# A transformer stage in one pipelined loop: q ahead of k, weights in six transfers, and one operation moved to another engine

## The chip, the core and the metric

The kernel runs on one core of a Trainium2 chip. The core has five engines with an instruction queue each: TensorE (PE; matrix products, and PEld, its weight loads), VectorE (DVE), ScalarE (ACT), GpSimd (POOL) and SyncE (SP, which here issues every DMA). They meet through semaphores: an instruction can wait until a semaphore has reached a count. SBUF is the working memory of 128 partitions; PSUM holds the results of TensorE in eight banks of 128 x 512 float32.

The metric is the time of one execution on the device, in microseconds (us). The kernel before took 2060.15 us, the median of 3 runs (2057.97 to 2062.15).

## What is computed

The reference has a first mixing stage, a stack of six transformer layers (DEPTH = 6), and a last stage of gated linear attention with experts. The change touches the six layers alone. Each takes x of 4 sequences of 512 tokens and 128 channels, shifts half of the channels by one token, and runs attention with 16 heads of 64 in windows of 32 tokens, and then a gated feed-forward part:

```python
def attn_layer(x, Wqkv, qs, ksc, Wo):
    q, k, v = jnp.split(x @ Wqkv, 3, -1)            # 128 -> 3 x 1024, then 16 heads of 64
    q = l2norm(q) * qs
    k = l2norm(k) * ksc
    q = q * cos * scale + rotate_half(q) * sin * scale
    k = k * cos * inv + rotate_half(k) * sin * inv
    out = local_attention(q, k, v)                  # windows of 32, looking 32 back; softmax
    return out @ Wo

def ffn_layer(x, g, bln, W1, b1, W2, b2):
    xn = (x - mu) / jnp.sqrt(var + 1e-05) * g + bln
    a, gate = jnp.split(xn @ W1 + b1, 2, -1)        # 341 columns each
    return a * jax.nn.gelu(gate, approximate=False) @ W2 + b2

for i in range(DEPTH):
    x = attn_layer(shift_tokens(x), Wqkv[i], ...) + x
    x = ffn_layer(shift_tokens(x), ln_g[i], ...) + x
```

## The kernel before

**Rows and units.** Everything lies channels by tokens: 128 partitions are the channels, 512 columns one sequence. A *row* is one sequence in one layer, so there are 24 rows (n = 4 x layer + b). A row has 8 *units* (u = 0 to 7), two for each of four groups of four heads; pi counts the groups over all rows, un the units. One loop runs over the units, from FIRST to LAST, and each engine has its own copy of it. In each pass an engine does its piece of several units at once: the scores of unit un, the turn and the attended values of unit un - 1, the projection of the q or k that is needed three to four units later (number i = un + 4; `i // 2` is the group, `i % 2` says which of the two), the norms of the one before it. The feed-forward part of row n - 1 is spread over the units of row n (`row_work`).

**TensorE** in a pass: `scores` (64 small products and a mask), `turn` (four transposes of the probabilities, into bank 6), `project` (six products of q or k), `norms`, `values` (six products of half the width), then what `row_work` has for this unit, then `attend` (32 products, into bank 6), and in unit 2 the feed-forward row's `mean`, in unit 5 its third `gate`. A product with float32 operands of 512 columns shows as two instructions (passes). In units 0, 1, 4, 5 and 7 the feed-forward part or the output projection adds six of them, in unit 6 four, in units 2 and 3 two.

**ACT** in a pass: `turned_out` (L903, after the turn), `square_first` (L874), `exponent` (L897), `rnorm` (L884 and L886), `square_second` (L879), `values_out` (L892; frees bank 4, which the next `values` and the third gate write), `heads_out` (L909; the attended values out of bank 6, which the next `turn` writes). In even units `values_out` waits for `attend` of the same pass, since it overwrites the values that these products read. In unit 6 `gelu` stands at the head of the pass: a table load (L923), three activations (L927) and a load of the old table (L929).

**DVE** in a pass: `maximum` (L1231, L1234), `rotation_second` (L1206 twice), `sums` (L1239, L1241), `scale` (L1225), `rotation_first` (L1206 twice). Then `row_work`: in unit 1 the residual (L1251), in unit 4 `result` (L1265, the feed-forward sum) and `normed_row` (L1256 a multiply, L1259 gain and bias), in units 6 and 7 `gated`. `rotation_second` waits for POOL's `rotate` of the unit before, since both use the buffer t4; `project` waits for `rotation_first`.

**POOL** in a pass: `normalise` (L1451), `square_sum` (L1436), `rotate` (L1446 and L1447, into the buffer qst or kst), and the splitting of the next layer's weights in the last row of a layer.

**SP** issues the transfers in the order of its loop. `place` (after `scale`) moves k out of kst with four transfers of 128 KB (L313), or q out of qst with eight of 64 KB (L318), into the layout that `scores` reads. `rotate` of the next q or k waits until the last one has left its buffer. `shift_row` (L337, L338; unit 1) moves the feed-forward row, after the residual. `shift_values` (L322, L323; odd units) waits for `values_out`. `load_weights` comes last: L291 is the next layer's Wqkv, L297 this layer's W1, both in unit 0 of a layer's second row.

The order of work is thus written out by hand, engine by engine; nothing reorders it.

## Time and profile before

| | |
|---|---|
| median of 3 runs | 2060.15 us |
| the profiled execution | 2059.06 us |
| its span, first to last instruction | 2057.2 us |
| granted clock of TensorE, mean | 0.968 |
| PE busy | 1838.6 us (89%) |
| DVE busy | 1598.7 us (78%) |
| ACT busy | 1344.9 us (65%) |
| POOL busy | 1235.1 us (60%) |
| the units' loop, first to last scores | from 191.3 us to some 1769 us |

The stretch that the change touches is the loop of 192 units. In it PE is busy 90% or more of nearly every slice. Such a share says that TensorE's waits are short; it doesn't say what they are. For that the reader needs the list of waits, and stretches cut at the same place of each row or unit, which can be compared with one another. A wait is put down to what released it: "PE bank L534 <- ACT arena L909" is time in which TensorE's turn stood still until ACT's copy of L909 was done.

### The profile page before, as it was taken

What the parts mean: (1) busy time and instruction counts of PE and PEld (TensorE: products, weight loads), DVE (VectorE), ACT (ScalarE), POOL (GpSimd) and SP (SyncE); (2) the same over time, 40 slices, a digit from 0 to 9 for tenths busy, and PEclk for the clock granted to TensorE, in tenths of its full rate; (3) what the DMA queues carried; (4) which work ended last, traced back from release to release, by engine and by line L of the source; (5) the groups of instructions that cost most, each with busy time, mean ns of one, the idle gap of its engine ahead of it and who ended that gap; (6) DMA issues with size and microseconds to landing.
All of it is one profiled execution on the core that took longest, in us unless ns stands there. A gap on an engine that the chain in (4) does not pass through costs nothing.

```text
span 2057.2 us, 59103 instructions
## 1 busy us (share of the span) xinstructions
PE 1838.6 (89%) x23984; PEld 1238.7 (60%) x24176; DVE 1598.7 (78%) x2353; ACT 1344.9 (65%) x2323; POOL 1235.1 (60%) x1085
## 2 busy tenths in 40 slices
PE   6176889999899999999999999989999999789997
PEld 2034666666666666666666666666666666426774
DVE  3745878888788887888878888878888888348997
ACT  4344777777677776777667767776777767464444
POOL 1764656775556865658755677556776665103764
PEclk9679999999999999999999999999999999999999
DMA  4002454444544445443453444444444444110000
GB/s 126 0 0 55 111 134 104 104 102 109 137 107 99 101 121 135 108 107 97 119 141 95 99 108 107 128 113 107 108 108 111 108 109 100 46 48 0 1 1 21
DMA packets 110937, 187.12 MB, mean 91 GB/s; under 512 B 25678, under 2 KB 43724, under 8 KB 109772
## 3 DMA queue, kind: packets, MB, share of 16 engines
q1 hardware_dynamic: 110668, 183.32, 35.7%
q8 instruction: 195, 3.19, 0.7%
q14 instruction: 74, 0.61, 0.1%
HBM read 21.76 MB, written 1.05 MB: 11 GB/s over the span
## 4 chain that ended last, share of the span: by engine, by line
PE 39%; DVE 19%; ACT 18%; issue 10%; POOL 9%; DMA 3%; SPq 2%; DVEq 0%; ACTq 0%; POOLq 0%
DVE arena L1206 7%; PE bank L562 6%; DVE arena L1225 4%; PE bank L551 4%; POOL arena L1446 3%; POOL arena L1447 3%; PE bank L495 3%; PE bank L522 2%; PE bank L730 2%; PE bank L720 2%; PE bank L534 2%; ACT arena L903 2%; ACT arena L884 2%; DMA arena<-xres 2%; PE bank L470 2%
## 5 line engine op out<-in xcount | busy, mean ns | idle before, releaser
L1206 DVE SCALAR_TENSOR_TENSOR arena<-bank,arena 128x512 f32<-128x512 f32 x768 | 539.3, 744 | 111.2 <-POOL arena L1447 60.4
L1451 POOL TENSOR_TENSOR arena<-arena 128x512 f32<-128x512 f32 x192 | 200.6, 1045 | 501.9 <-DVE arena L1241 501.9
L903 ACT ACTIVATE arena<-bank 64x512 f32<-64x512 f32 x384 | 227.4, 592 | 124.1 <-PE bank L534 121.3
L1446 POOL TENSOR_TENSOR arena<-arena 128x512 f32<-128x512 f32 x192 | 247.2, 1287 | 51.7 <-DVE arena L1206 39.2
L551 PEld LDWEIGHTS bank<-arena 128*64 128x64 f32 x6144 | 194.7, 138 | 128.0 <-issue 122.1
L1447 POOL TENSOR_TENSOR arena<-arena 128x512 f32<-128x512 f32 x192 | 256.2, 1334 | 0.0
L1436 POOL TENSOR_TENSOR arena<-arena 128x512 f32<-128x512 f32 x192 | 245.7, 1280 | 10.4 <-ACT arena L879 10.4
L1225 DVE SCALAR_TENSOR_TENSOR arena<-bank,arena 128x1024 f32<-128x1024 f32 x192 | 232.1, 1209 | 16.5 <-ACT bank L886 11.8
L522 PE MATMUL bank<-arena 128*32 128x64 f32 x12288 | 215.2, 223 | 11.3 <-DMA arena<-arena 11.3
L551 PE MATMUL bank<-arena 128*64 128x64 f32 x6144 | 221.2, 225 | 1.1 <-ACT arena L903 1.1
L522 PEld LDWEIGHTS bank<-arena 128*32 128x32 f32 x12288 | 184.5, 111 | 60.9 <-issue 52.1
L1231 DVE TENSOR_REDUCE arena<-bank 128x8 f32<-128x512 f32 x192 | 132.0, 687 | 105.0 <-remote 104.6
L495 PE MATMUL bank<-arena,blocks_s 128*128 128x512 f32 x384 | 196.8, 594 | 0.0
L470 PE MATMUL bank<-xs_hi,wq_hi 128*128 128x512 f32 x384 | 168.8, 439 | 29.6 <-DVE arena L1206 28.0
L892 ACT ACTIVATE arena<-bank 128x512 f32<-128x512 f32 x192 | 113.7, 592 | 112.0 <-PE bank L551 111.9
L473 PE MATMUL bank<-wq_hi,xs_hi 128*128 128x256 f32 x384 | 185.3, 482 | 0.0
L562 PE MATMUL bank<-arena 128*128 128x512 f32 x384 | 176.6, 592 | 0.7 <-ACT arena L909 0.7
L909 ACT ACTIVATE arena<-bank 128x512 f32<-128x512 f32 x192 | 114.3, 595 | 84.4 <-PE bank L551 84.1
L534 PE MATMUL bank<-ident_s,arena 128*128 128x128 f32 x768 | 118.1, 277 | 50.6 <-ACT arena L909 26.9
L1239 DVE TENSOR_REDUCE arena<-arena 128x8 f32<-128x512 f32 x192 | 130.0, 677 | 40.6 <-ACT arena L897 40.6
L472 PE MATMUL bank<-xs_lo,wq_hi 128*128 128x512 f32 x384 | 152.4, 397 | 0.0
L471 PE MATMUL bank<-xs_hi,wq_lo 128*128 128x512 f32 x384 | 152.0, 396 | 0.0
(243 smaller groups left out, 3746.9 us busy)
## 6 DMA issues: line engine op xcount, KB each, us to landing
arena<-arena SPq DMA_DIRECT2D x384, 128.0 KB
arena<-arena SPq DMA_DIRECT2D x768, 64.0 KB, 2.0
arena<-arena SPq DMA_DIRECT2D x96, 384.0 KB, 3.6
arena<-in_wqkv SPq DMA_DIRECT2D x6, 1536.0 KB, 8.2
arena<-arena SPq DMA_DIRECT2D x96, 96.0 KB, 3.5
arena<-in_wo SPq DMA_DIRECT2D x6, 512.0 KB, 4.9
xraw<-xres SPq DMA_DIRECT2D x24, 128.0 KB, 3.2
arena<-xres SPq DMA_DIRECT2D x24, 128.0 KB, 2.6
```

The costliest lines, as they stand in the source:

```text
L470: pe.matmul(o, w_at(wq_hi), hi, start=True, stop=False)
L495: pe.matmul(bank[2][:, :], blocks_s[:, :], sqs[:, i % 2, :], start=True, stop=True).then_inc(p["n2_mm"], 1)
L522: pe.matmul(bank[5][WIN * hd:WIN * hd + WIN, at_:at_ + 64], qbd[:, pi % 2, hd // 2, hd % 2, t0:t0 + WIN], kb[:, pi % 2, hd // 2, t0:t0 + 2 ...
L551: mm = pe.matmul(o[:, j // 2, :, j % 2, :], vb[:, pi % 2, 1 - j % 2, 2 * hf + j // 2, DH * hd:DH * hd + DH], pts[:, j, :, WIN * hd:WIN * h ...
L562: mm = pe.matmul(bank[3][:, :], wo_s[:, k, :], ot[:, k, :], start=(k == 0), stop=(k == 7))
L903: ins = act.activation(pts[rows, :, k, :], bank[6][rows, :].rearrange("p (j c) -> p j c", j=4), ACT.Copy)
L1206: return dve.scalar_tensor_tensor(t4[:, o, :], bank[a][:, :], lp[:, i // 2 // GROUPS // B, gain:gain + 1], rot_s[:, at_ + t, :], ALU.mult, ...
L1225: dve.scalar_tensor_tensor(turned, bank[2][:, None, :].to_broadcast([128, 2, T]), RN_MAX, turned, ALU.min, ALU.mult).then_inc(p["scale_dve ...
L1436: pool.tensor_tensor(sqs[:, i % 2, :], sqb[:, i % 2, 0, :], sqb[:, i % 2, 1, :], ALU.add).then_inc(p["sqadd"], 1)
L1446: pool.tensor_tensor(dst[:, 0, :], t4[:, 0, :], t4[:, 1, :], ALU.subtract)
L1447: pool.tensor_tensor(dst[:, 1, :], t4[:, 2, :], t4[:, 3, :], ALU.add).then_inc(p["rotadd"], 1)
L1451: pool.tensor_tensor(probs[:, un % 2], probs[:, un % 2], rc[:, un % 2, :, None].to_broadcast([128, UW, 2 * WIN]), ALU.mult) \
```

## The change

The order of TensorE's work is the same. Seven things differ:

1. q stands ahead of k (K, Q = 1, 0): q has the even numbers i, k the odd ones.
2. `place` is cut in two halves (pairs of heads); in unit 1 the row's two transfers (`shift_row`) stand between q's two halves.
3. Wqkv comes in six transfers of 512 columns (256 KB), one at the end of each of the units 2 to 7 of a layer's second row; W1 moves from unit 0 to unit 1.
4. GELU's table is loaded in unit 5, between `values_out` and `square_second`; the other load stays behind the three activations in unit 6.
5. On ACT, in odd units `values_out` comes ahead of `square_second`; in even units it goes behind `heads_out`.
6. The feed-forward row's gain and bias go from DVE to POOL (`gained_row`, behind `rotate` in unit 4).
7. On DVE in unit 4 the multiply stands ahead of `result`.

```diff
-K, Q = 0, 1
+K, Q = 1, 0
+QKV_CUTS = 6
...
-            def load_qkv(layer):
-                sp.dma_start(wraw, wqkv[layer, :, :]).then_inc(wqkv_in, 16)
+            def load_qkv(layer, cut):
+                cols = slice(cut * (3 * INNER // QKV_CUTS), (cut + 1) * (3 * INNER // QKV_CUTS))
+                sp.dma_start(wraw[:, cols], wqkv[layer, :, cols]).then_inc(wqkv_in, 16)
...
-                if b == 1 and u == 0 and layer + 1 < DEPTH:
+                if b == 1 and 8 - QKV_CUTS <= u and layer + 1 < DEPTH:
                     need(sp, p["split"], piece(layer, 3, V))
-                    load_qkv(layer + 1)
+                    load_qkv(layer + 1, u - 8 + QKV_CUTS)
...
-                if b == 1 and u == 0 and 0 < layer < DEPTH:
+                if b == 1 and u == 1 and 0 < layer < DEPTH:
                     need(sp, p["fa_mm"], 3 * (n - 1))
                     load_w1(layer)
...
                 if 0 <= i - 1 < 2 * NG:
-                    place(i - 1)
+                    place(i - 1, 0)
                 if u == 1 and 0 <= n - 1 < ROWS:
                     shift_row(n - 1)
+                if 0 <= i - 1 < 2 * NG:
+                    place(i - 1, 1)
...
             def gelu(m):
-                act.preload_act_table_set("gelu_and_others")
...
-                act.preload_act_table_set("natural_log_exp_and_others")
...
                 if u == 6:
                     gelu(m)
+                    act.preload_act_table_set("natural_log_exp_and_others")
...
                     rnorm(i - 1)
+                if un % 2 and 0 <= pi + 1 < NG:
+                    values_out(pi + 1, 1)
+                if u == 5 and 0 <= n - 1 < ROWS:
+                    act.preload_act_table_set("gelu_and_others")
                 if 0 <= i < 2 * NG:
                     square_second(i)
-                if 0 <= pi + 1 < NG:
-                    values_out(pi + 1, un % 2)
                 if 0 <= un - 1 < NU:
                     heads_out(un - 1)
+                if un % 2 == 0 and 0 <= pi + 1 < NG:
+                    values_out(pi + 1, 0)
...
             def normed_row(m):
-                layer = m // B
                 need(dve, p["frs_act"], m + 1)
                 dve.tensor_tensor(fxc, fxc, frs, ALU.mult).then_inc(p["fmul_dve"], 1)
-                need(dve, p["fmul_dve"], m + 1)
-                need(dve, p["fa_mm"], 3 * m)
-                dve.tensor_scalar(xh, fxc, lp[:, layer, L_G:L_G + 1], lp[:, layer, L_B:L_B + 1], ALU.mult, ALU.add) \
-                   .then_inc(p["xh_dve"], 1)
...
+                if u == 4 and 0 <= m < ROWS:
+                    normed_row(m)
                 if u == 4 and 0 <= m - 1 < ROWS:
                     result(m - 1)
...
-                if u == 4:
-                    normed_row(m)
...
+            def gained_row(m):
+                layer = m // B
+                need(pool, p["fmul_dve"], m + 1)
+                need(pool, p["fa_mm"], 3 * m)
+                pool.tensor_scalar(xh, fxc, lp[:, layer, L_G:L_G + 1], lp[:, layer, L_B:L_B + 1], ALU.mult, ALU.add) \
+                    .then_inc(p["xh_pool"], 1)
...
                     rotate(i)
+                if u == 4 and 0 <= n - 1 < ROWS:
+                    gained_row(n - 1)
```

Three places show what this does to the queues. The first is ACT's queue in units 5 and 6 of a row, before; the names are the kernel's semaphores that each instruction waits for:

```order
L897 ACTIVATE arena<-arena 128x512 [waits sub_dve]
L884 ACTIVATE arena<-bank,consts 128x512 [waits n2_mm]
L886 ACTIVATE bank<-arena,consts 128x512 [waits log_act]
L879 ACTIVATE arena<-bank 128x512 [waits rot_second]
L892 ACTIVATE arena<-bank 128x512 [waits pv_mm,v_mm]
L909 ACTIVATE arena<-bank 128x2x256 [waits pv_mm]
L923 ACT_TABLE_LOAD
L927 ACTIVATE arena<-bank,arena 128x512 [waits hh_dve,fg_mm] x2
L927 ACTIVATE arena<-bank,arena 85x512 [waits hh_dve,fg_mm]
L929 ACT_TABLE_LOAD
L903 ACTIVATE arena<-bank 64x4x128 [waits t_mm]
```

The same place of the changed kernel, whose lines have other numbers (L902 is the exponent, L897 the values' copy, L884 the second square, L914 the attended copy, L931 GELU):

```order
L902 ACTIVATE arena<-arena 128x512 [waits sub_dve]
L889 ACTIVATE arena<-bank,consts 128x512 [waits n2_mm]
L891 ACTIVATE bank<-arena,consts 128x512 [waits log_act]
L897 ACTIVATE arena<-bank 128x512 [waits pv_mm,v_mm]
L961 ACT_TABLE_LOAD
L884 ACTIVATE arena<-bank 128x512 [waits rot_second]
L914 ACTIVATE arena<-bank 128x2x256 [waits pv_mm]
L931 ACTIVATE arena<-bank,arena 128x512 [waits hh_dve,fg_mm] x2
L931 ACTIVATE arena<-bank,arena 85x512 [waits hh_dve,fg_mm]
L944 ACT_TABLE_LOAD
L908 ACTIVATE arena<-bank 64x4x128 [waits t_mm]
```

The values' copy has moved up by one place, and the first table load from behind the attended copy to ahead of the second square.

The second place is SP's queue in a row in which weights are loaded, from unit 0's transfers to those of unit 2, before (L318 is q, L313 is k, L337 and L338 the row, L322 and L323 the values):

```order
L318 DMA arena<-arena 32x512 [waits scale_dve]
L318 DMA arena<-arena 32x512 x7
L291 DMA arena<-in_wqkv 128x3072 [waits split]
L297 DMA arena<-in_w 128x682 [waits fa_mm]
L313 DMA arena<-arena 64x512 [waits scale_dve]
L313 DMA arena<-arena 64x512 x3
L337 DMA arena<-xres 64x512 [waits resid_dve,fxc_dve]
L338 DMA arena<-xres 64x511
L322 DMA arena<-arena 96x1024 [waits v_out]
L323 DMA arena<-arena 32x768
L318 DMA arena<-arena 32x512 [waits scale_dve]
L318 DMA arena<-arena 32x512 x7
```

And after, in the same kind of row, from unit 1's transfers to the end of unit 2 (L320 is q, L315 k, L339 and L340 the row, L300 W1, L294 one sixth of Wqkv):

```order
L320 DMA arena<-arena 32x512 [waits scale_dve]
L320 DMA arena<-arena 32x512 x3
L339 DMA arena<-xres 64x512 [waits resid_dve,fxc_dve]
L340 DMA arena<-xres 64x511
L320 DMA arena<-arena 32x512 [waits scale_dve]
L320 DMA arena<-arena 32x512 x3
L324 DMA arena<-arena 96x1024 [waits v_out]
L325 DMA arena<-arena 32x768
L300 DMA arena<-in_w 128x682 [waits fa_mm]
L315 DMA arena<-arena 64x512 [waits scale_dve]
L315 DMA arena<-arena 64x512
L294 DMA arena<-in_wqkv 128x512 [waits split]
```

Both weight transfers have moved behind the row's, and the big one is now a sixth of itself and stands behind k's (of which two issues more stand ahead of it, which are not repeated here).

The third place is POOL's queue in unit 4 and the beginning of unit 5, after (L1452 and L1453 are `rotate`, L1465 is the new `gained_row`, L1457 `normalise`, L1442 `square_sum`):

```order
L1457 TENSOR_TENSOR arena<-arena 128x512 [waits rec_dve]
L1442 TENSOR_TENSOR arena<-arena 128x512 [waits n2_mm,sq_act]
L1452 TENSOR_TENSOR arena<-arena 128x512 [waits q_in,rot_dve]
L1453 TENSOR_TENSOR arena<-arena 128x512
L1465 TENSOR_SCALAR arena<-arena 128x512 [waits fa_mm,fmul_dve]
L1457 TENSOR_TENSOR arena<-arena 128x512 [waits rec_dve]
```

Before, nothing stood between the rotation and the next `normalise`, and the rotation of an even unit was one of k; now it is one of q, which waits for q's eight transfers (q_in).

## Rows read from the trace of the kernel before

**Rows 1.** TensorE's waits: engine, line <- releaser: total us, times, longest

```profile
PE bank L470 <- DVE arena L1206: 28.0, 40, 4.8
PE bank L534 <- ACT arena L909: 26.9, 68, 0.8
PE bank L569 <- DMA arena<-xres: 20.0, 6, 4.1
...
PE bank L522 <- DMA arena<-arena: 11.3, 19, 1.6
```

**Rows 2.** Units 0, 1, 5, 7: length, engines' busy times, clock, DMA, GB/s

```profile
1253.56:1261.95 8.39, 8.23 (x124) 5.71 (x122) 7.29 (x11) 4.71 (x8) 6.88 (x8) 1.00 0.65 162
1261.95:1270.54 8.59, 8.28 (x125) 5.73 (x122) 6.42 (x10) 5.68 (x10) 6.13 (x7) 1.00 0.29 66
...
1293.09:1302.13 9.04, 8.49 (x124) 5.55 (x121) 8.93 (x13) 6.82 (x12) 5.07 (x5) 1.00 0.26 62
...
1309.68:1319.09 9.41, 8.53 (x125) 5.70 (x122) 9.27 (x14) 6.14 (x11) 6.35 (x6) 1.00 0.25 58
```

**Rows 3.** Stretches, whole rows: first with weight loads, an ordinary one, last

```profile
251.60:319.60 68.00, 61.69 (x949) 43.71 (x955) 53.82 (x81) 48.17 (x81) 41.06 (x35) 0.97 0.49 124
...
1253.56:1319.09 65.53, 62.57 (x955) 43.77 (x959) 54.77 (x81) 48.04 (x81) 42.95 (x38) 1.00 0.45 112
1319.09:1389.83 70.74, 64.21 (x954) 44.61 (x959) 55.04 (x81) 48.22 (x81) 40.10 (x34) 0.98 0.50 126
```

**Rows 4.** Timeline of DVE, units 4 to 5: start, us, instruction

```profile
1294.00 1.33 DVE L1256 TENSOR_TENSOR arena<-arena 128x512 f32<-128x512 f32 x1
1295.37 1.40 DVE L1259 TENSOR_SCALAR arena<-arena 128x512 f32<-128x512 f32 x1
```

**Rows 5.** Timeline of POOL, the same place

```profile
1293.50 1.29 POOL L1446 TENSOR_TENSOR arena<-arena 128x512 f32<-128x512 f32 x1
```

**Rows 6.** Timeline of ACT, units 5 and 6; in brackets idle time before

```profile
1298.13 0.63 ACT L897 ACTIVATE arena<-arena 128x512 f32<-128x512 f32 x1 [1.15 <-DVE arena L1234]
...
1300.47 0.59 ACT L892 ACTIVATE arena<-bank 128x512 f32<-128x512 f32 x1
...
1301.57 1.28 ACT L923 ACT_TABLE_LOAD   x1
...
1304.72 1.28 ACT L929 ACT_TABLE_LOAD   x1
1306.01 1.20 ACT L903 ACTIVATE arena<-bank 64x512 f32<-64x512 f32 x2
```

**Rows 7.** Timeline of PE, units 5 to 7: gates, attended values, third gate, turn

```profile
1297.91 1.88 PE L586 MATMUL bank<-arena 128*128 128x512 f32 x4
1299.72 1.15 PE L551 MATMUL bank<-arena 128*64 128x64 f32 x32
1301.12 1.09 PE L586 MATMUL bank<-arena 128*85 128x512 f32 x2 [0.24 <-ACT arena L892]
...
1311.28 0.63 PE L534 MATMUL bank<-ident_s,arena 128*128 128x128 f32 x4 [0.51 <-ACT arena L909]
```

**Rows 8.** Single lines: shortest/median/longest in ns, first and last start

```profile
L1500 POOL TENSOR_SCALAR arena<-arena,par x8: 768/772/775, 31.9 to 124.7; 128x512 f32<-128x512 f32 x8
L1521 POOL TENSOR_SCALAR arena<-arena,par x4: 1995/2360/2853, 70.7 to 88.6; 128x512 f32<-128x512 f32 x4
L1256 DVE TENSOR_TENSOR arena<-arena x24: 681/1332/1340, 295.2 to 1798.2; 128x512 f32<-128x512 f32 x24
```

**Rows 9.** Timeline of SP's queue, units 1 and 2: k, the row's second transfer

```profile
1268.97 2.42 SPq L313 DMA_DIRECT2D arena<-arena  x4
...
1272.07 1.81 SPq L338 DMA_DIRECT2D arena<-xres  x1
```

**Rows 10.** Timeline of POOL, rotation of unit 2

```profile
1278.75 1.29 POOL L1446 TENSOR_TENSOR arena<-arena 128x512 f32<-128x512 f32 x1 [0.31 <-DVE arena L1206]
```

**Rows 11.** DMA issues: count, KB each, median us to landing; q's

```profile
arena<-arena SPq DMA_DIRECT2D x768, 64.0 KB, 2.0
```

More of the change, by code:

```diff
@@ L301, in load_w2, with place @@
                 sp.dma_start(w2_s[0:FF - 256, 2, :], w2[layer, 256:FF, :]).then_inc(w2_in, 16)
-            def place(i):
+            def place(i, pair):
                 if i == Q:
@@ L355, in _ @@
             sp.dma_start(lp, lparams.rearrange("l p c -> p l c")).then_inc(lp_in, 16)
-            load_qkv(0)
+            for cut in range(QKV_CUTS):
+                load_qkv(0, cut)
             load_out(0)
@@ L480, in project @@
                 n, g = pi // GROUPS, pi % GROUPS
-                if kind == K:
+                if kind == Q:
                     need(pe, p["split"], piece(n // B, g, KQ))
```

24 lines of the change are left out of this document (12 added, 12 removed).

## The prediction

> **What bounds the kernel now.** I read the list of waits first, with TensorE's rows alone [rows 1]. Leaving out the start's single long wait, four causes stand on top: DVE's rotation releases the next projection (28.0 us), the attended values' copy on ACT releases the turn of the probabilities (26.9), the feed-forward row's transfer releases the mean (20.0 in six waits), and the transfers of q and k release the scores (11.3). A wait of another engine counts only as far as it shows here, so these four are what can be won.
>
> Then I cut one ordinary row of tokens into its eight units [rows 2]. Units 0, 1, 4, 5 and 7 run the same TensorE work: scores, turn, projection, norms, values, attended values, and six passes of 512 columns for the feed-forward part or the output projection. So they should last the same, and unit 0 shows what that is: 8.39 us. Unit 1 takes 8.59, unit 5 takes 9.04, unit 7 takes 9.41. The granted clock is 1.00 in all of them, so the difference is waiting: 0.2, 0.65 and 1.02 us in each of some 23 rows.
>
> Last I cut whole rows [rows 3]. An ordinary one takes 65.53 us. In five rows, the second of each layer but the last, the next layer's weights are loaded; the first of them takes 68.00 and the last 70.74, with a granted clock of 0.97 to 0.98.
>
> The change has an answer to each of these places. I go through them in order of price, on the profiled execution of 2059.06 us (its span is 2057.2; the median of the runs shown is 2060.15, 1.1 above it).
>
> **Weights in six transfers.** Before, the 1536 KB transfer and the 341 KB one are issued on SP just ahead of k's four and the row's two transfers, and the mean waits up to 4.1 us for the row [rows 1]. After, the row's transfers leave first, the 341 KB follow behind them, and the 1536 KB come in pieces of 256 KB at the end of units 2 to 7, when SP has nothing older to issue. They are needed two rows later, so their own landing is free. The removed excess is 68.00 - 65.53 = 2.5 in the first such row and 70.74 - 65.53 = 5.2 in the last [rows 3]; with the three between priced as the last, 2.5 + 4 x 5.2 = 23.3. I take 20: the 341 KB now stand ahead of k's transfers, and each piece adds an issue to SP. Bounds: 10 (pieces still collide with q) to 23.
>
> **Gain and bias of the normalized row on POOL, the multiply first.** In unit 5 ACT's exponent waits 1.15 us for DVE's subtraction [rows 6], because DVE first runs the feed-forward row's multiply (1.33 us) and then its gain and bias (1.40) [rows 4]. The change takes the 1.40 away and puts the multiply ahead of the residual addition. DVE then reaches the maximum as soon as the scores are there, and the 1.15 us go. What is late next is ACT itself, which has no other wait from there to the next turned copy.
>
> How long the multiply lasts is open. It took 1.33 behind POOL's rotation, which began 0.5 us earlier [rows 4, 5]; its shortest case is 0.68 [rows 8]. Moved up, it starts where the residual addition did, 0.16 us ahead of POOL, so I take 0.68. The Trainium skill (SBUF — State Buffer, Who interferes with whom) has a rule for it: a DVE instruction with two SBUF inputs and a POOL instruction that reads SBUF exclude each other for a whole instruction, and the earlier one wins. The trace agrees: 1294.00 + 1.33 is the end of POOL's instruction plus about 0.54. With 1.33 the maximum would come some 0.2 us too late for ACT, or 5 us over 23 rows; that is inside my range.
>
> The price on POOL: the same operation, with two columns of parameters, took 772 ns at the kernel's start (eight times) and another of its kind 2360 [rows 8]. POOL's rotation is delayed by the multiply to about 1294.0 + 1.3 and 1.3 = 1296.6, so the gain and bias end at 1297.4 with 0.77 or 1299.0 with 2.36. The gates start at 1297.91 [rows 7], and 0.15 earlier after the change. I take 0.77, since it is the same operation, so nothing waits; the other end costs 1.2 us per row. The same section says that a DVE instruction with at most one SBUF input leaves POOL alone. What DVE runs at that moment reads its other input from PSUM, and by that rule 0.77 stands.
>
> **GELU's table a unit ahead, values' copy ahead of the square.** From the exponent to the turned copy of unit 6 ACT is busy without a gap, 1298.13 to 1306.01 [rows 6]. If it only started 1.15 earlier, the copy of the attended values would meet TensorE's product, which ends at 1299.72 + 1.15 = 1300.87 [rows 7], and 0.9 of the 1.15 would be lost there. The table load (1.28 us) now stands ahead of that copy and fills the hole. So the turned copy of unit 6 comes 1.15 us earlier, plus what unit 5 itself loses.
>
> Unit 5 loses two waits. The third gate stood 0.24 us behind the values' copy [rows 7], some 0.3 with its restart; this copy now comes ahead of the square and of the table, over 1 us earlier. And the turn waits for the attended copy of unit 4; this wait, which unit 1 has too, I read from unit 1's excess of 0.2 [rows 2] and count at 0.15. In even units that copy now goes first. So unit 5 falls from 9.04 to about 8.59: -0.45.
>
> Unit 7: ACT and DVE are 1.15 + 0.15 = 1.3 us earlier, TensorE arrives 0.45 earlier, so 0.85 of the 1.02 us is relieved. The attended copy, for which unit 7's turn waits 0.51 [rows 7], goes ahead of the values' copy there too; the last release is then DVE's rotation. Unit 7 falls to 8.55.
>
> **Attended values copied first** also takes 0.15 off unit 1.
>
> **q ahead of k.** The last transfers ahead of the scores are now k's four, not q's eight, so the 11.3 us of waiting for them [rows 1] mostly end. But in rows where that wait is missing the next projection waits for DVE instead (the 28.0 of [rows 1]); I count 2 us, with bounds 0 and 7. The cost: POOL overwrites q's buffer one unit after SP started to read it. In unit 1, SP got its k at 1268.97 and the row's second issue ended at 1273.88 [rows 9]; with four issues of q before and four behind (0.6 to 0.7 us each) the last leaves at about 1276.1 and lands 2.0 us later [rows 11], at 1278.1. POOL wants the buffer at 1278.75 [rows 10]. A margin of 0.65; one slow issue, like the second of the row's (1.81) [rows 9], eats it. I put 2 us for all rows, with bounds 0 and 25 (1.1 us in each).
>
> **Sum.** 20 + 23 x 0.85 (19.6) + 23 x 0.45 (10.4) + 23 x 0.15 (3.5) + 2 - 2 = 53.5 us. 2059.06 - 53.5 = 2005.6, and on the median's level about 2006.
>
> **The rivals.**
> - The table only changes places. ACT carries the same work in units 5 and 6, two loads included, and if its stretch does not get shorter unit 7 keeps its wait. For it: that stretch has no gap [rows 6]. Against it: the 1.15 ahead of it. Without unit 7's 19.6: 2026.
> - POOL's gain and bias become unit 5's wait. For it: the 2360 ns row, and POOL's margin of 0.36 us (1297.76 less 1297.4). Against: the same operation's 772 ns. 1.2 x 23 = 28: 2034.
> - Slower than before: q's buffer. POOL's rotation waits until q has landed, DVE's second rotation waits for POOL (t4 is shared), the projection waits for DVE, and in units 2 and 3, the short ones, nothing makes that up. It costs more than the change gains once the last q lands 0.65 + 53.5 / 23 = 3.0 us later than I place it. Transfers queued that badly do stand in the trace: the mean's longest wait is 4.1 us [rows 1]. As late as that in every row, 4.1 - 0.65 = 3.4 us x 23 = 79: 2085. Against it: only where the 1536 KB stood ahead.
>
> **How the numbers follow.** About 4 us (0.2%) is what a measurement can tell from no change. Chances: forecast 0.68, with its own range 1993 to 2017; the table 0.15; POOL 0.08; q's buffer 0.06; gains and new waits cancel 0.03. The first three are all faster: 0.91, I say 0.90, with 0.03 for the same and 0.07 for slower. The range is 1992 to 2032: it takes in the table rival and POOL at nearly its bound, and leaves out q's buffer and the tails.
>
> **What would show it.** Unit 7 at 8.5 to 8.7 us and unit 5 near 8.6; the turn's wait for the attended copy gone from TensorE's list; the mean's wait for the row gone, and weight-loading rows as long as others at clock 1.00; the third gate waiting for nothing; ACT's exponent in unit 5 without a wait. Wrong would be: gates that wait for POOL, POOL's rotation that waits for a DMA and DVE behind it, or a unit 7 that still takes 9.2 us or more, its wait only moved to DVE's rotation.

## The result, and the profile after

The changed kernel takes 1999.17 us, the median of 4 runs (1997.70 to 2001.87), against 2060.29 us (2057.97 to 2062.15) for the kernel before in the same runs: a ratio of 0.9705, 95% interval 0.9689 to 0.9722. 2006 us was forecast, with a range of 1992 to 2032. The profiled execution of the changed kernel has a span of 1996.7 us (2057.2 before) and a mean granted clock of 0.972 (0.968 before).

TensorE's waits in the changed kernel (engine, line <- releaser: total us, times, longest). L475 is the projection's first product, L527 the scores', L539 the turn, L574 the mean:

```profile
PE bank L475 <- DVE arena L1216: 26.3, 29, 4.3
...
PE bank L527 <- issue: 4.2, 5, 1.7
PE bank L539 <- POOL arena L1457: 3.7, 10, 1.3
PE bank L574 <- DMA arena<-xres: 3.7, 1, 3.7
...
PE bank L539 <- ACT arena L914: 0.8, 1, 0.8
```

Against [rows 1]: the turn's wait for ACT's attended copy was 26.9 us in 68 waits; only one of 0.8 us is left. The mean's wait for the row was 20.0 us in six waits, and only the last row's is left, which stands behind the loop. The scores' wait for DMA is gone from the list as such. The projection's wait for DVE is nearly as large as before, 26.3 against 28.0, though its place has changed: in unit 7 it fell from 8.7 to 0.6 us over all rows, and in unit 4 it rose from 3.2 to 8.7.

Units 0, 1, 4, 5 and 7 of row 16 in the changed kernel (start and end, length, busy times of PE, PEld, DVE, ACT and POOL, clock, DMA's share, GB/s), to be laid beside [rows 2]:

```profile
1214.11:1222.50 8.39, 8.39 (x125) 5.71 (x121) 7.29 (x11) 4.70 (x8) 6.87 (x8) 1.00 0.57 148
1222.50:1230.92 8.42, 8.42 (x126) 5.73 (x122) 6.41 (x10) 5.68 (x10) 6.15 (x7) 1.00 0.34 78
1244.47:1253.47 9.00, 8.65 (x126) 5.74 (x122) 7.55 (x12) 6.18 (x11) 6.43 (x6) 1.00 0.45 113
1253.47:1262.03 8.56, 8.56 (x126) 5.56 (x122) 7.55 (x12) 7.65 (x13) 5.48 (x6) 1.00 0.40 108
1269.58:1278.03 8.45, 8.45 (x125) 5.70 (x121) 8.30 (x14) 5.76 (x10) 5.40 (x5) 1.00 0.30 65
```

TensorE is now busy from end to end in units 0, 1, 5 and 7. Unit 4 is the one that still waits, 0.35 us here and some 0.6 longer than unit 0.

Whole rows of the changed kernel, the first with weight loads, an ordinary one, and the last with weight loads, to be laid beside [rows 3]:

```profile
252.56:316.07 63.51, 61.67 (x957) 42.82 (x953) 52.27 (x80) 48.10 (x81) 41.94 (x36) 1.00 0.50 128
1214.11:1278.03 63.92, 63.57 (x962) 43.74 (x958) 52.73 (x80) 47.88 (x81) 43.62 (x39) 1.00 0.46 115
1278.03:1342.21 64.18, 63.46 (x962) 43.77 (x958) 53.03 (x80) 47.87 (x81) 40.87 (x35) 1.00 0.53 135
```

The load rows (those in which weights are loaded) are as long as the ordinary one, and the clock is 1.00 in them where it was 0.97 and 0.98.

To see where the 60.5 us of the span went, I cut the whole loop of both traces at each unit's first score product and added up the 24 lengths of each unit number (23 of unit 7, since the loop is taken up to the last unit's first product):

| unit | 0 | 1 | 2 | 3 | 4 | 5 | 6 | 7 | loop |
|---|---|---|---|---|---|---|---|---|---|
| before | 199.2 | 206.7 | 185.1 | 175.0 | 201.7 | 215.5 | 177.7 | 217.0 | 1577.9 |
| after | 199.9 | 201.7 | 165.8 | 165.5 | 210.0 | 204.4 | 178.9 | 194.8 | 1520.9 |
| difference | +0.7 | -5.0 | -19.3 | -9.5 | +8.3 | -11.1 | +1.2 | -22.2 | -57.0 |

The start is the same (191.3 and 191.6 us). The end behind the loop is 288.0 us before and 284.2 after; that difference is taken up further down.

### The profile page after: what moved, and what is told of

Read it like the earlier page. It is cut to its first block, busy times and chain, and to the rows that moved or that the text cites. A ratio compares the mean times of both kernels' runs of the same rounds, so it can differ in the third digit from the quotient of the medians.

```text
span 1996.7 us, 59326 instructions
## 1 busy us (share of the span) xinstructions
PE 1853.9 (93%) x24176; PEld 1234.1 (62%) x24176; DVE 1553.2 (78%) x2329; ACT 1340.0 (67%) x2323; POOL 1249.9 (63%) x1109
## 4 chain that ended last, share of the span: by engine, by line
PE 66%; DVE 12%; POOL 9%; ACT 6%; issue 5%; SPq 1%; DMA 1%; DVEq 0%; POOLq 0%; ACTq 0%
PE bank L556 7%; PE bank L567 7%; PE bank L527 6%; PE bank L500 6%; DVE arena L1216 5%; PE bank L475 3%; PE bank L608 3%; PE bank L477 3%; PE bank L476 3%; PE bank L539 3%; PE bank L591 3%; PE bank L600 3%; POOL arena L1452 2%; POOL arena L1453 2%; PE bank L735 2%
## 5 line engine op out<-in xcount | busy, mean ns | idle before, releaser
L1457 POOL TENSOR_TENSOR arena<-arena 128x512 f32<-128x512 f32 x192 | 200.2, 1043 | 409.3 <-DVE arena L1251 409.3
L908 ACT ACTIVATE arena<-bank 64x512 f32<-64x512 f32 x384 | 226.8, 591 | 107.7 <-PE bank L539 105.0
L1452 POOL TENSOR_TENSOR arena<-arena 128x512 f32<-128x512 f32 x192 | 255.0, 1328 | 48.0 <-DVE arena L1216 38.0
L1442 POOL TENSOR_TENSOR arena<-arena 128x512 f32<-128x512 f32 x192 | 245.6, 1279 | 34.0 <-ACT arena L884 34.0
L914 ACT ACTIVATE arena<-bank 128x512 f32<-128x512 f32 x192 | 114.4, 596 | 204.9 <-PE bank L556 204.9
L1453 POOL TENSOR_TENSOR arena<-arena 128x512 f32<-128x512 f32 x192 | 246.2, 1282 | 0.0
L527 PE MATMUL bank<-arena 128*32 128x64 f32 x12288 | 211.3, 220 | 4.3 <-issue 4.2
L527 PEld LDWEIGHTS bank<-arena 128*32 128x32 f32 x12288 | 180.5, 110 | 50.3 <-issue 40.7
L475 PE MATMUL bank<-xs_hi,wq_hi 128*128 128x512 f32 x384 | 169.3, 441 | 27.9 <-DVE arena L1216 26.3
L478 PE MATMUL bank<-wq_hi,xs_hi 128*128 128x256 f32 x384 | 185.1, 482 | 0.0
L889 ACT ACTIVATE arena<-bank,consts 128x512 f32<-128x512 f32 x192 | 131.3, 684 | 16.8 <-PE bank L500 16.8
L1244 DVE TENSOR_TENSOR arena<-bank,arena 128x512 f32<-128x512 f32 x192 | 132.7, 691 | 6.6
```

Source lines behind the costliest of these rows:

```text
L475: pe.matmul(o, w_at(wq_hi), hi, start=True, stop=False)
L527: pe.matmul(bank[5][WIN * hd:WIN * hd + WIN, at_:at_ + 64], qbd[:, pi % 2, hd // 2, hd % 2, t0:t0 + WIN], kb[:, pi % 2, hd // 2, t0:t0 + 2 ...
L908: ins = act.activation(pts[rows, :, k, :], bank[6][rows, :].rearrange("p (j c) -> p j c", j=4), ACT.Copy)
L1442: pool.tensor_tensor(sqs[:, i % 2, :], sqb[:, i % 2, 0, :], sqb[:, i % 2, 1, :], ALU.add).then_inc(p["sqadd"], 1)
L1452: pool.tensor_tensor(dst[:, 0, :], t4[:, 0, :], t4[:, 1, :], ALU.subtract)
L1453: pool.tensor_tensor(dst[:, 1, :], t4[:, 2, :], t4[:, 3, :], ALU.add).then_inc(p["rotadd"], 1)
```

## The experiments

All are edits of the changed kernel. Lengths of units and rows are read as in the table above. Ratios are to the kernel before, run on the same chip with each.

**1. GELU's table back, and gain and bias back: unit 7.** Two runs, each undoing one of the two edits on which the forecast's unit 7 rested. The first:

```diff
             def gelu(m):
+                act.preload_act_table_set("gelu_and_others")
                 for j, (f0, fn) in enumerate(FT):
...
-                if u == 5 and 0 <= n - 1 < ROWS:
-                    act.preload_act_table_set("gelu_and_others")
```

> The changed kernel with GELU's table loaded in unit 6 again, at the head of the pass, all else as changed. Theory (the load fills the hole in which ACT waits for the attended product of unit 5): the attended copy of unit 5 waits again, GELU and all behind it come about 1.0 us later, unit 7 goes from 8.45 back to about 9.4 with the wait on DVE's rotation, unit 5 stays at 8.57; 23 x 0.95 = 22 us and some 1.7 at the end: 2020 to 2024. Rival (two loads cost the same wherever they stand): 1999, unit 7 still 8.45.

The second puts gain and bias back on DVE, behind the multiply, with the residual addition first:

```diff
...
+                dve.tensor_scalar(xh, fxc, lp[:, layer, L_G:L_G + 1], lp[:, layer, L_B:L_B + 1], ALU.mult, ALU.add) \
+                   .then_inc(p["xh_pool"], 1)
...
-                if u == 4 and 0 <= n - 1 < ROWS:
-                    gained_row(n - 1)
```

> The changed kernel with the feed-forward row's gain and bias on DVE again and the residual addition ahead of the multiply again. Theory (DVE's maximum is late by it, ACT's exponent in unit 5 waits and ACT has no hole left to make it up): the exponent waits 0.8 to 1.2 us, unit 7 rises by 0.85 to 1.3 to 9.3 or more, unit 5 stays near 8.57: 2017 to 2028. Rival (DVE's work in unit 5 was not on the path; the table alone relieved unit 7): 1999 to 2002.

Measured: 2026.54 us (ratio 0.9828, interval 0.9805 to 0.9850) and 2031.07 us (0.9853, 0.9830 to 0.9876), both above the ranges expected (up to 2024 and 2028). Each loses all that unit 7 had won and more: 9.68 and 9.66 us, against 9.41 before and 8.45 after. With either one undone, nothing is left of unit 7's gain; a run with both undone was not made. ACT's timeline in row 16 says why. Shown are the exponent of unit 5 (L902), the attended copy (L914), the two table loads and the turned copy of unit 6 (L908). The changed kernel:

```profile
1257.09 0.62 ACT L902 ACTIVATE arena<-arena 128x512 f32<-128x512 f32 x1
...
1259.55 1.28 ACT L961 ACT_TABLE_LOAD   x1
...
1261.34 0.59 ACT L914 ACTIVATE arena<-bank 128x512 f32<-128x512 f32 x1
...
1263.66 1.28 ACT L944 ACT_TABLE_LOAD   x1
1264.96 1.19 ACT L908 ACTIVATE arena<-bank 64x512 f32<-64x512 f32 x2
```

With the table load back in unit 6, the same stretch (idle time before an instruction in brackets):

```profile
1278.15 0.62 ACT L902 ACTIVATE arena<-arena 128x512 f32<-128x512 f32 x1
...
1282.20 0.60 ACT L914 ACTIVATE arena<-bank 128x512 f32<-128x512 f32 x1 [1.11 <-PE bank L556]
1282.82 1.28 ACT L928 ACT_TABLE_LOAD   x1
...
1287.26 1.20 ACT L908 ACTIVATE arena<-bank 64x512 f32<-64x512 f32 x2
```

With gain and bias back on DVE:

```profile
1278.90 0.63 ACT L902 ACTIVATE arena<-arena 128x512 f32<-128x512 f32 x1 [1.33 <-DVE arena L1244]
...
1281.36 1.28 ACT L961 ACT_TABLE_LOAD   x1
...
1286.78 1.20 ACT L908 ACTIVATE arena<-bank 64x512 f32<-64x512 f32 x2
```

From the exponent to the turned copy the changed kernel takes 1264.96 - 1257.09 = 7.87 us, from a start 3.62 us into unit 5. Before it was 1306.01 - 1298.13 = 7.88 [rows 6], from a start at 5.04. With the load back the start stays early (3.62), but the stretch lasts 9.11: the 1.11 us of hole in front of the attended copy are time that the load had filled. With gain and bias on DVE the stretch is 7.88, but it starts at 5.05. So the two make one step: one edit lets ACT start 1.4 us earlier, the other keeps it from losing that again.

**2. Only the order on DVE back.** The residual addition ahead of the multiply, with gain and bias still on POOL:

```diff
-                if u == 4 and 0 <= m < ROWS:
-                    normed_row(m)
                 if u == 4 and 0 <= m - 1 < ROWS:
                     result(m - 1)
+                if u == 4 and 0 <= m < ROWS:
+                    normed_row(m)
```

> The changed kernel with the residual addition ahead of the multiply on DVE, gain and bias still on POOL. Theory (the multiply and POOL's rotation exclude each other, the earlier one wins): the multiply takes 1.33 us instead of 0.68, the maximum of unit 5 comes about 0.65 later, ACT's exponent some 0.2 to 0.5 later, unit 7 rises by as much: 2002 to 2010, and about 1.2 of it at the end of the loop. Rival without exclusion: the multiply stays at 0.68, 1999 to 2000.

Measured: 2002.84 us (1999.64 to 2007.26), ratio 0.9709, interval 0.9683 to 0.9734; the changed kernel's is 0.9705. The two lines are those of the multiply in this run and in the changed kernel (shortest, median and longest in ns):

```profile
L1266 DVE TENSOR_TENSOR arena<-arena x24: 681/1335/1344, 293.8 to 1746.7; 128x512 f32<-128x512 f32 x24
```

```profile
L1266 DVE TENSOR_TENSOR arena<-arena x24: 678/681/691, 292.2 to 1737.8; 128x512 f32<-128x512 f32 x24
```

The multiply doubles, as the theory said, so the rival, in which it stays at 0.68, fell. But the cost that the theory hung on it did not come: the exponent in unit 5 still starts at 3.62 us and the unit still takes 8.57. The sum over unit 5 is 204.4 us in both, and over unit 7 it is 195.2 against 194.8. The median lies in the theory's range, but not by its mechanism: the profiled run is the longest of the four (2007.26 us), and the 4.8 us that its loop is longer lie in units 3 and 4 of a few rows. The order has no worth that these runs show.

**3. The values' copy back in its old place.**

```diff
-                if un % 2 and 0 <= pi + 1 < NG:
-                    values_out(pi + 1, 1)
...
+                if 0 <= pi + 1 < NG:
+                    values_out(pi + 1, un % 2)
                 if 0 <= un - 1 < NU:
                     heads_out(un - 1)
-                if un % 2 == 0 and 0 <= pi + 1 < NG:
-                    values_out(pi + 1, 0)
```

> The changed kernel with the values' copy behind the second square and ahead of the attended copy in all units, the table still in unit 5 ahead of the square. Theory: unit 1 back to 8.59, unit 5 to 9.1 to 9.3 (the turn's 0.15 and a third gate that waits 0.4 to 0.6 for the values' copy, which now stands behind the table), unit 7 up by 0 to 0.5: 2016 to 2030. Rival (only the table and DVE's relief count): 1999 to 2003.

Measured: 2021.45 us, ratio 0.9802, interval 0.9779 to 0.9824. Unit 1 is 8.59 us again, unit 5 is 9.21, unit 7 8.58. TensorE's list in this run has a line that the changed kernel's lacks, the third gate behind the values' copy:

```profile
PE bank L591 <- ACT arena L897: 8.5, 22, 0.4
```

Over the rows units 1, 5 and 7 lose 5.7, 14.1 and 2.9 us. With the table load in unit 5, a copy that stands behind it keeps bank 4 for longer than in the kernel before, so unit 5 ends above the 9.04 of [rows 2].

**4. The weights: what freed the load rows?** The first run loads Wqkv in one transfer at unit 0 again, with W1 there too:

```diff
-QKV_CUTS = 6
+QKV_CUTS = 1
...
-                if b == 1 and 8 - QKV_CUTS <= u and layer + 1 < DEPTH:
+                if b == 1 and u == 0 and layer + 1 < DEPTH:
...
-                if b == 1 and u == 1 and 0 < layer < DEPTH:
+                if b == 1 and u == 0 and 0 < layer < DEPTH:
```

> The next layer's projection weights in one transfer again and the feed-forward's first weights again at unit 0, as in the kernel before; the rest is the changed kernel's (1999.2 us; its five load rows take 63.5 to 65.1 us, ordinary ones 64.1). Theory (the whole transfer stands ahead of the row's, so that the mean waits, and TensorE's clock falls behind it): the five load rows take 68 to 70 us each again, 20 us in all, 2017 to 2022 us, with waits of the mean for DMA in five rows. Rival (the two pairs' new place beside the row's transfers is what freed the load rows, not the pieces): 1999 to 2004 us and no wait of the mean.

Measured: 1997.27 us, ratio 0.9699, interval 0.9684 to 0.9714. My theory fell: load rows of 63.5 to 64.2 us, and one wait of the mean in the loop, of 0.6. The pieces are not what freed these rows. The rival as I put it named the pairs beside the row; the queue of SP in load row 5 offers another candidate. Wqkv is L294 here, k is L315, q L320, the row L339 and L340:

```profile
513.87 2.96 SPq L315 DMA_DIRECT2D arena<-arena  x4
516.87 0.58 SPq L294 DMA_DIRECT2D arena<-in_wqkv  x1
517.50 0.44 SPq L300 DMA_DIRECT2D arena<-in_w  x1
521.26 2.45 SPq L320 DMA_DIRECT2D arena<-arena  x4
523.81 0.54 SPq L339 DMA_DIRECT2D arena<-xres  x1
```

The DMA issues of the same place (KB each, us to landing) say that the 1536 KB landed 6.7 us after 516.87, at 523.6, just ahead of the row's issue:

```profile
arena<-in_wqkv SPq DMA_DIRECT2D x1, 1536.0 KB, 6.7
```

In unit 0 SP now ends with k's four transfers, where before it ended with q's eight. So the big transfer leaves 6.9 us ahead of the row, where before the distance was 5.2 (529.51 to 534.72 in the trace of before). To try this, k was put ahead of q again, first with the pieces, then with the whole transfer:

```diff
-K, Q = 1, 0
+K, Q = 0, 1
...
-                if kind == Q:
+                if kind == K:
                     need(pe, p["split"], piece(n // B, g, KQ))
```

> k is turned and placed ahead of q again, as before; the rest is the changed kernel's (1999.2 us). Theory: the scores of unit 3 wait for q again (about 0.5 us a row), but in the changed kernel the projection of unit 4 waits for VectorE by about as much, so one wait takes the place of the other: 1998 to 2004 us, with the unit lengths of 3 and 4 changed against each other (3 longer by 0.4 to 0.6, 4 shorter by about as much). Rival (the order is worth its whole wait): 2007 us or more, unit 3 longer and unit 4 not shorter.

> Both at once: the next layer's projection weights in one transfer at unit 0 with the feed-forward's first weights, and k turned and placed ahead of q; the rest is the changed kernel's (1999.2 us). Each of these alone measured as the changed kernel (1997.3 and 1999.0 us), with load rows of 64.0 us. Theory (either part alone frees the load rows: with q first only k's four transfers, not q's eight, stand ahead of the weights in SyncE's queue, so the whole transfer is issued about 2 us earlier and is out of the row's way; in pieces it is out of the way anyhow): with both undone the row's transfers land 5 us after the mean wants them, the five load rows take 67 to 69.5 us, and the time is 2013 to 2022 us, with waits of the mean for DMA in five rows. Rival (the pairs split around the row's transfers, which stays here, is what freed them): 1997 to 2001 us, load rows 64 us.

Measured: k first with the pieces 1998.96 us, ratio 0.9705 (0.9692 to 0.9718), load rows 63.5 to 64.0 us. With the whole transfer 2011.64 us, ratio 0.9771 (0.9747 to 0.9795), load rows 64.0 to 66.9 us, and five waits of the mean in the loop (the sixth, of 3.7, is the last row's):

```profile
PE bank L574 <- DMA arena<-xres: 13.1, 6, 3.7
```

SP's queue in the same load row of that run, and what became of its transfers:

```profile
522.73 0.58 SPq L294 DMA_DIRECT2D arena<-in_wqkv  x1
523.36 0.46 SPq L300 DMA_DIRECT2D arena<-in_w  x1
525.21 1.14 SPq L315 DMA_DIRECT2D arena<-arena  x2
527.16 0.46 SPq L339 DMA_DIRECT2D arena<-xres  x1
...
arena<-in_wqkv SPq DMA_DIRECT2D x1, 1536.0 KB, 7.0
...
arena<-xres SPq DMA_DIRECT2D x1, 128.0 KB, 5.5
```

The row leaves 4.4 us behind the weights, while they are still under way to 529.7, and takes 5.5 us to land. So either edit alone, the pieces or q ahead of k, frees the load rows, and together they win no more than one. But the time came out below my 2013, and the traces give back less than the medians: the loop is 7.4 us longer here than in the changed kernel, and the five load rows together 5.8 us longer, of the 28.4 that they had lost (349.7 us before, 321.3 after, 327.1 here). In unit 2, where the mean waits, about half of the excess is back: over the five load rows it takes 54.7 us before, 34.4 after and 44.2 here. Of the 10.5 us that did not come back, 6.9 are shorter waits of the mean (five of 16.3 us in all before, five of 9.4 here). The rest fits TensorE's clock: behind the mean's wait it was granted at 0.50 for the last 0.9 to 2.6 us of unit 2 in each load row before, and in none here. Why the waits are shorter has a reading and no run of its own, so it stays open: the row now stands between k's two pairs, behind two transfers and not four, and its second transfer landed 7.6 us into unit 2 in this run's row 5 and 9.8 in that row before.

The run with k first and the pieces also answers for the scores' wait. Units 3 and 4 together take 376.7 us before, 375.5 after and 375.4 with k first, but split as 175.0 + 201.7, 165.5 + 210.0 and 175.0 + 200.4. The scores' wait for q left unit 3, and the projection's wait for DVE in unit 4 took its place.

**5. The row behind both pairs of q.**

```diff
                     place(i - 1, 0)
+                    place(i - 1, 1)
                 if u == 1 and 0 <= n - 1 < ROWS:
                     shift_row(n - 1)
-                if 0 <= i - 1 < 2 * NG:
-                    place(i - 1, 1)
```

> The row's two transfers stand behind both of q's pairs in unit 1, not between them; the rest is the changed kernel's (1999.2 us). Theory: they are issued four transfers later (about 2.5 us), and what the mean has to spare in unit 2 is less than that: the mean waits 1 to 1.5 us in each of 23 rows, 2020 to 2032 us, with a wait of the mean for DMA as the largest of TensorE's waits for DMA. Rival (the mean has the 2.5 us to spare, and the place between the pairs is worth nothing): 1998 to 2002 us, no wait of the mean in the loop.

Measured: 2023.96 us, ratio 0.9823, interval 0.9802 to 0.9845. The mean (L573 here) waits in every row:

```profile
PE bank L573 <- DMA arena<-xres: 37.8, 24, 3.7
...
PE bank L474 <- DVE arena L1215: 19.4, 12, 4.8
```

The theory holds, 1.5 us in each of 23 rows. Unit 2 grows by 36.6 us in all. The second line shows why the kernel loses only about 25: TensorE comes later to the projection of unit 4, whose wait for DVE goes (unit 4 loses 11.3 us). With q ahead of k, the place between the pairs is what keeps the row in time.

**6. W1 a unit later still.** The load of W1 at `u == 2`, behind k, and not at `u == 1`.

> The feed-forward's first weights are loaded a unit later (unit 2), behind k and not ahead of it; the rest is the changed kernel's (1999.2 us). Theory: in the four or five load rows the scores of unit 4 no longer wait for k (0.8 to 1.7 us a row there), but behind them the projection waits for VectorE as in every row: 1996 to 1998 us, unit 4 of the load rows as in the other rows (9.0 us). Rival (the wait is worth its whole length, or the transfer only collides with another one at its new place): 1992 to 1995 us, or 1999 us and more.

Measured: 1997.89 us, ratio 0.9699 (0.9686 to 0.9712). The scores' wait of 4.2 us is down to one of 0.2, so it was W1 ahead of k that caused it. Unit 3 gives back 4.5 us over the rows, unit 4 takes 3.0 more. 1.3 us by the medians is less than these runs can tell from nothing; in the traces most of the wait changes its place, as the theory said.

**7. The last wait: unit 4.** DVE's second rotation waits for POOL's two instructions, though its first half needs only one of them. The next run gives that one a semaphore of its own:

```diff
...
-                need(dve, p["rotadd"], i)
+                need(dve, p["rothalf"], i)
                 turned_by(i, 1, 1, 1)
+                need(dve, p["rotadd"], i)
...
-                pool.tensor_tensor(dst[:, 0, :], t4[:, 0, :], t4[:, 1, :], ALU.subtract)
+                pool.tensor_tensor(dst[:, 0, :], t4[:, 0, :], t4[:, 1, :], ALU.subtract).then_inc(p["rothalf"], 1)
```

> VectorE's first rotation instruction of a group waits only for the one POOL instruction that reads the same quarter, not for both (a semaphore of its own behind the first); the rest is the changed kernel's (1999.2 us). Theory: in unit 3 VectorE then starts its rotations up to 0.7 us earlier, but its scaling behind them waits for ScalarE's norms, which end at 6.04 us of the unit, 0.1 us ahead of where the scaling begins now; so the projection of unit 4 still waits for VectorE by nearly as much, and the time is 1997 to 2000 us. Rival (POOL's second instruction is all that VectorE waits for): unit 4 falls from 9.0 to 8.4 us, 1987 to 1990 us.

Measured: 1990.24 us (1988.48 to 1992.37), ratio 0.9668, interval 0.9652 to 0.9684, which lies wholly below that of the changed kernel. In the ordinary rows it went as the theory said: unit 4 is 8.97 us, and DVE's scaling (L1236) in unit 3 now waits for ACT's norms:

```profile
1234.77 1.22 DVE L1236 SCALAR_TENSOR_TENSOR arena<-bank,arena 128x1024 f32<-128x1024 f32 x1 [0.38 <-ACT bank L891]
```

The theory's time was still wrong, because it looked at ordinary rows alone. Row 0, in which no feed-forward work fills TensorE's time, is 4.6 us shorter. It is shown for the changed kernel and then for this one:

```profile
191.60:252.56 60.96, 50.46 (x890) 37.18 (x889) 48.52 (x74) 41.59 (x73) 39.58 (x33) 1.00 0.43 108
```

```profile
189.00:245.41 56.41, 47.62 (x881) 37.21 (x888) 50.27 (x75) 41.44 (x73) 40.36 (x34) 1.00 0.47 116
```

The other rows give 3.5 us together. The start was 2.6 us shorter too, but it varies by more than that among the other kernels (189.5 to 193.1 us).

Next, ACT's norms of unit 3 were made earlier: the feed-forward row's square goes from the head of ACT's unit 3 to POOL, and the variance's product (`spread`) stands behind `attend`. The half-turn semaphore stays, and W1 is loaded at `u == 2`, as in experiment 6.

```diff
...
-                act.activation(fsq, fxc, ACT.Square).then_inc(p["fsq_act"], 1)
...
+                pool.tensor_tensor(fsq, fxc, fxc, ALU.mult).then_inc(p["fsq_pool"], 1)
...
                     rotate(i)
+                if u == 3 and 0 <= n - 1 < ROWS:
+                    centred_square(n - 1)
```

> On top of the half-turn semaphore: the feed-forward norm's square is computed by POOL behind the rotation in unit 3 and no more by ScalarE at the head of that unit, the variance's matmul stands behind the attention's, and the feed-forward's first weights are loaded a unit later. The rest is the changed kernel's (1999.2 us). Theory: ScalarE's norms of unit 3 come 0.6 us earlier, so VectorE's scaling and the rotations of unit 4 do too, and the projection's wait in unit 4 (0.35 to 0.55 us, with what it holds up behind it 9.0 against 8.4 us) goes: 23 x 0.5 = 11 us and about 1 us of the load rows, 1985 to 1990 us. Rival (the variance comes too late for ScalarE's logarithm at the head of unit 4, or POOL's extra 1.3 us delays its normalising): 1998 us or more, with a new wait for POOL or ScalarE in units 3 to 5.

Measured: 2171.10 us, ratio 1.0542, interval 1.0525 to 1.0558: the rival, and far beyond its figure. POOL's and then TensorE's timeline at the end of unit 3 in row 16 (the square is L1459, the variance's product L579):

```profile
1355.35 1.26 POOL L1447 TENSOR_TENSOR arena<-arena 128x512 f32<-128x512 f32 x1 [0.31 <-DVE arena L1210]
1356.57 1.26 POOL L1448 TENSOR_TENSOR arena<-arena 128x512 f32<-128x512 f32 x1
1357.78 1.04 POOL L1459 TENSOR_TENSOR arena<-arena 128x512 f32<-128x512 f32 x1
```

```profile
1358.88 2.07 PE L579 MATMUL bank<-arena,mean_s 128*128 128x512 f32 x2 [5.84 <-POOL arena L1459]
```

The fault is mine and one of place. POOL's rotation of a unit starts when DVE's last rotation of that unit is done, so what I put behind it came a whole unit late, and TensorE stood 5.84 us. Over 23 rows these waits are 136 of the 180 us that the kernel lost against the half-turn kernel. Most of the rest came behind them: TensorE's granted clock, 1.00 in these units of the half-turn kernel, is 0.50 here from 1358.88 to 1363.00, the lower of its two levels (1.2 and 2.4 GHz). The two passes of the variance's product took a median of 1140 ns each against 591, and the next unit's scores 1.94 us against 1.10. Yet the same trace shows POOL without work for 1.74 us earlier in the unit. The last run puts the square there, ahead of `normalise`, with all else as in that run:

```diff
+                if u == 3 and 0 <= n - 1 < ROWS:
+                    centred_square(n - 1)
                 if 0 <= un < NU:
                     normalise(un)
```

> As the run with the square on POOL, but the square stands at the head of POOL's unit 3, ahead of its normalising, where the trace of that run shows POOL without work from 3.87 to 5.60 us of the unit; all else the same (half-turn semaphore, first feed-forward weights a unit later, variance's matmul behind the attention's). Theory (the wait of 5.8 us a row in the run before came of the square's place behind a rotation that starts at the end of the unit alone): no wait of the variance, unit 3 at 6.7 us, VectorE's scaling 0.5 us earlier and with it the projection of unit 4, which falls from 9.0 to 8.4 or 8.5 us; against the half-turn kernel (1990.2 us) 23 x 0.5 = 11 us and about 1 us of the load rows: 1976 to 1982 us. Rival (POOL is late with the next unit's sums or normalising, or VectorE and POOL hold each other up in unit 3): 1988 us or more, with waits for POOL in units 3 and 4.

Measured: 1986.25 us (1984.74 to 1987.99), ratio 0.9644, interval 0.9621 to 0.9666. The interval lies wholly below that of the changed kernel. Units 3 and 4 of row 16:

```profile
1226.95:1233.83 6.88, 6.72 (x117) 5.02 (x117) 6.63 (x11) 5.07 (x10) 5.82 (x6) 1.00 0.74 192
1233.83:1242.24 8.41, 8.25 (x121) 5.72 (x121) 7.65 (x12) 5.54 (x10) 6.04 (x6) 1.00 0.47 117
```

Unit 4 is down to 8.41 us, as the theory said; rows 1 to 22 lose 11.4 us there, from 193.9 to 182.5. But the time is 4 us above its range, for the most part because unit 3 grew by 4.8 over the same rows. In each row the variance at the unit's end costs 0.2 us (6.68 to 6.88), 4.4 in all. In the five rows in which POOL splits weights in unit 2 it comes to the square late, and unit 3 takes 0.7 us more, 3.4 in all. Some 3 us come off in the load rows, whose scores no longer wait behind W1. The list has the new wait, in which the longest of the six stands behind the loop:

```profile
PE bank L579 <- POOL arena L1459: 5.0, 6, 2.0
```

Against the half-turn kernel the medians differ by 4.0 us, but the two ran on different chips and the intervals of their ratios overlap; the loop in the profiles is 5.0 us shorter. That the square itself gains is therefore likely and not certain.

## Why the prediction was right, and where not

The sign, the likeliest case and the size of the sum held: 53.5 us were forecast, 61.1 measured. (2060.15 less 53.5 is 2006.7; the forecast says about 2006.) Not every step behind the sum held:

- **Unit 7** (19.6 us): 22.2. It fell to 8.45 us, not 8.55. The mechanism is the one given, and experiment 1 showed that without either of its two parts the gain is gone. The rival in which the table merely changes places fell with it: ACT's stretch is as long as before (7.87 and 7.88 us), but starts earlier.
- **Unit 5** (10.4 us): 11.1, to 8.56 us against 8.59 expected. The third gate has no wait left, and the exponent has one, of 0.3 us. **Unit 1** (3.5 us): 5.0, to 8.42 us.
- **The multiply** at 0.68: 678 to 691 ns in all 24 rows. Moved 0.17 us ahead of POOL's rotation the multiply is short and the rotation takes 1.66 us and not 1.29, and behind it the multiply is 1335 ns again (experiment 2). The Trainium skill (SBUF — State Buffer, Who interferes with whom) has the rule that the earlier of two such instructions holds the other up; these runs agree. What was wrong is the price: I put 5 us on the long multiply, and it cost nothing measurable.
- **Gain and bias on POOL** at 0.77: 757 to 777 ns. The next two lines are POOL's gain and bias and TensorE's gates in row 16; 1257.54 against 1258.12 leaves 0.58 us where 0.36 were forecast, and over all rows the gates waited for POOL once, 0.6 us, so the POOL rival fell.

```profile
1256.78 0.76 POOL L1465 TENSOR_SCALAR arena<-arena 128x512 f32<-128x512 f32 x1
```

```profile
1258.12 1.88 PE L591 MATMUL bank<-arena 128*128 128x512 f32 x4
```

- **Weights in six transfers** (20 us): the load rows lost 28.4 us in all, 8.1 of it the gain of five ordinary rows (1.6 each), which leaves 20.3. The size was right and the step was wrong: it credits the pieces, and experiment 4 measured no loss without them. q ahead of k does the same by itself. With both undone only 5.8 us of the 28.4 came back, and in unit 2 about half of its excess, so why the mean waits less even then stays open; the row's place between k's pairs is a reading. I had counted only what each edit does to the rows of the trace before, and not what the other edits already do there.
- **q ahead of k** (2 us for the scores' wait, -2 for q's buffer): 0 and some -1.4. The scores' wait became the projection's wait for DVE to the last tenth (375.5 against 375.4 us in units 3 and 4), where I had let 2 of 11.3 through. q's last transfer of row 16 landed 7.00 us into unit 2, not 7.56, and POOL takes up the buffer at 8.21, so in most rows the margin was about 1.2 us and not 0.65. But the slower rival's mechanism was there in two rows: in rows 8 and 18 q landed at 8.50 and 9.04, POOL's rotation waited 0.7 and 1.3 us for it (2.0 us, the only waits of that line for a DMA), and unit 4 took 9.40 and 9.95 us where its neighbours take 8.97 to 9.2.
- **The row between q's pairs** had no term of its own. It was inside the buffer's sum only, and it is worth 24.8 us against a place behind both pairs (experiment 5).
- **Load rows**: as long as others and at clock 1.00, as said, but with the scores waiting behind W1, 4.2 us in five waits, for which the 3.3 us between 23.3 and 20 were kept.
- **The end behind the loop** is 3.8 us shorter, and no step foresaw it. I do not credit it to the change. The next rows are 40 us of that end before, after, and with the table load back (the column behind POOL's is the clock):

```profile
1790.00:1830.00 40.00, 30.67 (x50) 10.87 (x50) 13.09 (x20) 19.78 (x25) 0.33 (x8) 0.79 0.21 61
```

```profile
1733.30:1773.30 40.00, 30.92 (x54) 10.67 (x54) 15.78 (x24) 22.96 (x29) 1.10 (x9) 0.83 0.21 61
```

```profile
1764.70:1804.70 40.00, 30.87 (x56) 10.87 (x56) 16.58 (x25) 23.17 (x29) 1.10 (x9) 0.87 0.21 61
```

The clock granted there is 0.79, 0.83 and 0.87, a mean of its two levels, and the ends last 288.0, 284.2 and 281.9 us. Over the other kernels, all with the change's code in that stretch, they last 282.7 to 287.8 us. The end of the kernel before is the longest of all, but by 0.2 us.

So part of the near hit is luck. The loop alone gave 57.0 us, 3.5 more than forecast, most of it in units 7 and 1. q's two terms, which cancelled in the forecast, came to some -1.4. The weights' 20 us came, but they do not hang on the edit that the step credits, and 3.8 us came behind the loop, where no term looked.

## What to carry to other kernels

When several edits answer one wait, price them together and then each without the others: here undoing either one of two edits lost 27 to 32 us, and two others bought the same gain twice (undoing one lost nothing, undoing both 12 us by the medians and 7 by the loops of the profiles). A wait that is taken away is won only if nothing is due at the same moment behind it, so read the two neighbouring units as one sum. Before an instruction is moved to an engine that looks idle, read from its timeline at which moment of the unit it is idle: the same square on the same engine cost some 180 us in one place and 3 us of waits in the loop in the other.

## What was not expected of the hardware

- A transfer of 128 KB took 2.6 to 2.9 us to land beside small ones in the changed kernel's row 5, and 5.5 in row 5 of experiment 4's last run, where it was issued 4.4 us behind one of 1536 KB in the same queue.
- POOL's square of one array took 1032 to 1058 ns, as did `normalise` (1032 to 1048), a product with a small operand that is repeated. Its additions and subtractions of two different arrays of that size have medians of 1279 to 1287 ns. Whether the operation or the operands make the difference, these runs do not tell.
- DVE's multiply and POOL's rotation, started 0.17 us apart, took 0.68 and 1.66 us; with the rotation first by 0.5 us they took 1.33 and 1.29 [rows 4, 5]. Of this pair the one that started first ran at its own length, and the other took longer.
